# Splitting the value weights in halves and taking two value products per quarter in the first stage of an attention and expert kernel

### What does this kernel compute?

```python
xn = layernorm(x)                                  # 2048 x 512
q, k, v = xn @ Wq + bq, xn @ Wk + bk, xn @ Wv + bv # 16, 4 and 4 heads of 128
s = softmax(mask(rope(q) @ rope(k).T / 4)) @ v     # 4 query heads share a key head
s = s @ Wo + bo
logits = xn @ gate_w.T                             # 32 experts
scores = sqrt(softplus(logits))
chosen = top_k(scores + bias, 6)                   # at most 192 tokens an expert
y = sum_of_chosen_experts(xn) + shared_expert(xn)
out = x + s * silu(y)
```

### What was edited?

The value bias `bv` gets a semaphore of its own, so that GpSimd's splitting of it waits for this load and the constants, and no longer for two other small loads. ScalarE makes the high part of the value weights in two halves, after the second and the fourth transposed tile, where it made them in one piece ahead of the first. VectorE takes the rest of each half behind it, and the first value product waits for each half apart. FRONT has two value products per quarter for the first three quarters, so that 10 tiles of values are left for the time after the logits.

```diff
--- before.py
+++ after.py
@@ -132,6 +132,7 @@
 
         x_loaded = [sem(f"x_loaded{q}") for q in range(NG)]
         x_half_loaded, gw_loaded, bias_chain = sem("x_half_loaded"), sem("gw_loaded"), sem("bias_chain")
+        bv_loaded = sem("bv_loaded")
         gw_ready, one_ready = sem("gw_ready"), sem("one_ready")
         const_loaded, small_loaded, wv_loaded, rope_loaded, tok_loaded = (
             sem(n) for n in ("const_loaded", "small_loaded", "wv_loaded", "rope_loaded", "tok_loaded"))
@@ -160,7 +161,7 @@
         for t in range(NT):
             FRONT.append(("transpose", t))
             if t % 4 == 3:
-                if t + 1 < NT:
+                for _ in range(2 if t + 1 < NT else 0):
                     FRONT.append(("values", EARLY_V))
                     EARLY_V += 1
                 FRONT.append(("logits", t // 4))
@@ -217,7 +218,7 @@
             pool.memset(zero_u[:, :], 0).then_inc(zero_ready, 1)
 
             pool.wait_ge(const_loaded, 16)
-            pool.wait_ge(small_loaded, 48)
+            pool.wait_ge(bv_loaded, 16)
             first, second, unit = (cst[0:2, C_ID + k:C_ID + k + 1].to_broadcast([2, C]) for k in (0, 1, C_ONES - C_ID))
             bias_steps = [0]
 
@@ -238,6 +239,7 @@
             bias_rows(bv, top_row, bv_parts)
             pool.wait_ge(xt_ready, NT)
             pool.wait_ge(parts_ready, 1)
+            pool.wait_ge(small_loaded, 32)
             bias_rows(bo, top_row, bo_parts)
             pool.wait_ge(tok_loaded, 16)
             pool.wait_ge(table_cleared, 16)
@@ -270,7 +272,7 @@
         @block.scalar
         def _(act):
             act.dma_start(gw[:, :, :], ins["gate_w"]).then_inc(gw_loaded, 16)
-            act.dma_start(bv[:, :], ins["bv"].rearrange("a c -> (a c)").partition_broadcast(2)).then_inc(small_loaded, 16)
+            act.dma_start(bv[:, :], ins["bv"].rearrange("a c -> (a c)").partition_broadcast(2)).then_inc(bv_loaded, 16)
             act.dma_start(bo[:, :], ins["bo"].rearrange("a c -> (a c)").partition_broadcast(2)).then_inc(small_loaded, 16)
             act.dma_start(ebias[:, :], ins["ebias"].partition_broadcast(P)).then_inc(small_loaded, 16)
             act.dma_start(tok[:, :], ins["tok"]).then_inc(tok_loaded, 16)
@@ -284,6 +286,10 @@
                 act.wait_ge(xt_psum, t + 1)
                 nc.scalar.activation(xt_hi[:, :, t * P:(t + 1) * P],
                                      p_t[:, t % 2, :].rearrange("p (c n) -> p c n", c=NC), ACT.Copy).then_inc(xt_hi_ready, 1)
+                if t in (1, 3):
+                    half = slice(t - 1, t + 1)
+                    act.wait_ge(wv_loaded, 16)
+                    nc.scalar.activation(wv_hi[:, half, :], wv[:, half, :], ACT.Copy).then_inc(wv_hi_ready, 1)
                 if t % 4 == 3 and t + 1 < NT:
                     deviation(t // 4 + 1)
 
@@ -302,8 +308,6 @@
                 nc.scalar.activation(w_hi[:, b, :], w_raw[:, b, 0:C], ACT.Copy).then_inc(w_hi_ready, 1)
 
             deviation(0)
-            act.wait_ge(wv_loaded, 16)
-            nc.scalar.activation(wv_hi[:, :, :], wv[:, :, :], ACT.Copy).then_inc(wv_hi_ready, 1)
             do = {"transpose": transposed, "logits": logits, "values": value_rows}
             for what, at in FRONT:
                 do[what](at)
@@ -384,6 +388,7 @@
                 return last
 
             def rest_of_values(c):
+                dve.wait_ge(wv_hi_ready, c // 2 + 1)
                 v.tensor_tensor(wv_lo[:, c:c + 2, :], wv[:, c:c + 2, :], wv_hi[:, c:c + 2, :].bitcast(F32),
                                 ALU.subtract).then_inc(wv_ready, 1)
 
@@ -412,14 +417,12 @@
                     col = slice(t * P, (t + 1) * P)
                     v.tensor_tensor(xt_lo[:, :, col], p_t[:, t % 2, :].rearrange("p (c n) -> p c n", c=NC),
                                     xt_hi[:, :, col].bitcast(F32), ALU.subtract).then_inc(xt_ready, 1)
-                    if t == 1:
-                        dve.wait_ge(wv_hi_ready, 1)
-                        rest_of_values(0)
+                    if t in (1, 3):
+                        rest_of_values(t - 1)
                     if 0 < q < NG - 1:
                         dve.wait_ge(x_loaded[q + 1], 16)
                         last = statistics((t + 4,))
                 if q == 0:
-                    rest_of_values(2)
                     dve.wait_ge(gw_loaded, 16)
                     link(v.tensor_copy(gw_hi[:, :, :], gw[:, :, :]))
                     v.tensor_tensor(gw_lo[:, :, :], gw[:, :, :], gw_hi[:, :, :].bitcast(F32), ALU.subtract).then_inc(gw_ready, 1)
@@ -455,7 +458,7 @@
             link(v.tensor_tensor(ra, ra, rc, ALU.add))
             link(v.tensor_scalar(ra, ra, 0.5, None, ALU.mult))
             score = ra
-            dve.wait_ge(small_loaded, 48)
+            dve.wait_ge(small_loaded, 32)
             link(v.tensor_tensor(rb, score, ebias[:, :].unsqueeze(1).to_broadcast([P, NT, E]), ALU.add))
             for t in range(NT):
                 last = v.max(top[:, t, :], rb[:, t, :])
@@ -568,12 +571,12 @@
             def values(t):
                 a = slice(t * P, (t + 1) * P)
                 pe.wait_ge(xt_ready, t + 1)
-                if t == 0:
-                    pe.wait_ge(wv_ready, 2)
                 if t >= 2:
                     pe.wait_ge(v_evicted, t - 1)
                 out = p_v[:, t % 2, :]
                 for c in range(NC):
+                    if t == 0 and c % 2 == 0:
+                        pe.wait_ge(wv_ready, c // 2 + 1)
                     three_passes(nc, out, xt_hi[:, c, a], xt_lo[:, c, a], wv_hi[:, c, :], wv_lo[:, c, :], c == 0, False)
                 if t == 0:
                     pe.wait_ge(parts_ready, 1)
```

### What does the profiler show before the change?

How to read it: one execution, slowest core, us unless ns; L and a number is a source line. 1 busy time by engine, 2 the same in 40 slices (tenths; PEclk the granted TensorE clock), 3 DMA queues, 4 the chain that set the end, 5 groups by cost and what they waited for, 6 DMA issues and landing times.

```text
span 1921.8 us, 31238 instructions
## 1 busy us (share of the span) xinstructions
PE 1853.5 (96%) x10050; PEld 1543.8 (80%) x10050; DVE 1462.7 (76%) x2777; ACT 1135.9 (59%) x2413; POOL 711.0 (37%) x541
## 2 busy tenths in 40 slices
PE   6999999999999999999999999999999999999998
PEld 3678888778888878888888888788878888887776
DVE  7787787378888788888788887888876676666776
ACT  2345554266776676766676766666765777761221
POOL 1157721432110521212421105212116777547775
PEclk9999999999999999999999999999999999999999
DMA  6243333411221111211212211111315999987742
GB/s 238 94 129 118 121 119 107 140 63 43 74 69 46 50 56 45 86 53 39 61 39 78 67 47 53 52 49 34 94 56 171 310 307 304 311 275 267 277 166 81
DMA packets 139112, 230.17 MB, mean 120 GB/s; under 512 B 29937, under 2 KB 71025, under 8 KB 132472
## 3 DMA queue, kind: packets, MB, share of 16 engines
q1 hardware_dynamic: 61280, 137.22, 21.3%
q10 hardware_dynamic: 62872, 66.31, 10.9%
q0 software_dynamic: 14848, 25.26, 4.3%
HBM read 173.97 MB, written 67.31 MB: 126 GB/s over the span
## 4 chain that ended last, share of the span: by engine, by line
PE 83%; DVE 7%; DMA 5%; ACT 2%; issue 2%; POOL 0%; ACTq 0%; DVEq 0%; POOLq 0%; SPq 0%
PE banks L77 17%; PE banks L79 16%; PE banks L78 16%; PE banks L1064 11%; PE banks L1041 6%; PE banks L1043 6%; PE banks L1042 6%; PE banks L1353 4%; DVE head_out L1017 3%; DMA dn_raw<-in_wdn 2%; DMA inv_cols<-inverse_sums 2%; PE banks L1355 2%; PE banks L1131 1%; DMA rows_raw<-xn_rows,index 1%; DVE chunk_min L975 0%
## 5 line engine op out<-in xcount | busy, mean ns | idle before, releaser
L918 ACT ACTIVATE pt_hi<-banks 128x512 fp32r<-128x512 f32 (+3 forms) x640 | 342.4, 535 | 281.3 <-PE banks L1064 276.6
L999 DVE TENSOR_TENSOR pt_lo<-banks,pt_hi 128x512 fp32r<-128x512 f32 (+3 forms) x640 | 389.7, 609 | 107.3 <-ACT pt_hi L918 100.2
L904 ACT ACTIVATE prob<-banks,row_min 128x512 f32<-128x512 f32 (+3 forms) x640 | 397.2, 621 | 45.8 <-DVE row_min L992 33.7
L1064 PE MATMUL banks<-cst,prob 128*128 128x128 f32 x2176 | 342.8, 273 | 0.6 <-DVE pt_lo L999 0.6
L1064 PEld LDWEIGHTS banks<-cst,prob 128*128 128x128 f32 x2176 | 270.5, 141 | 59.4 <-DVE pt_lo L999 4.2
L811 POOL TENSOR_TENSOR left<-pair_raw,cst 128x512 fp32r<-128x512 f32 x64 | 83.3, 1302 | 616.4 <-PE banks L1043 606.1
L77 PE MATMUL banks<-pt_hi,bands 128*128 128x512 f32 (+3 forms) x640 | 284.7, 445 | 21.0 <-DVE head_out L1017 20.4
L975 DVE TENSOR_REDUCE chunk_min<-banks 128x1 f32<-128x512 f32 (+1 forms) x384 | 251.6, 655 | 44.8 <-PE banks L1043 29.0
L1041 PE MATMUL banks<-right,left 128*128 128x512 f32 (+3 forms) x640 | 238.3, 372 | 7.7 <-ACT prob L904 7.2
L79 PE MATMUL banks<-pt_hi,bands 128*128 128x512 f32 (+3 forms) x640 | 233.6, 365 | 0.0
L78 PE MATMUL banks<-pt_lo,bands 128*128 128x512 f32 (+3 forms) x640 | 233.6, 365 | 0.0
(11 more groups left out here) (220 smaller groups left out, 3826.0 us busy)
## 6 DMA issues: line engine op xcount, KB each, us to landing
pair_raw<-in_wgu SPq DMA_DIRECT2D x32, 1024.0 KB, 8.1
qk_heads<-t SPq DMA_DIRECT2D x80, 256.0 KB, 2.5
pair_raw<-qk_heads SPq DMA_DIRECT2D x80, 256.0 KB, 3.4
inv_cols<-inverse_sums ACTq DMA_DIRECT2D x64, 256.0 KB, 3.1
o_heads<-head_out ACTq DMA_DIRECT2D x64, 256.0 KB, 2.4
pair_raw<-o_heads SPq DMA_DIRECT2D x16, 1024.0 KB, 4.9
dn_raw<-in_wdn ACTq DMA_DIRECT2D x30, 512.0 KB, 6.8
expert_rows<-rows_out ACTq DMA_DIRECT2D x32, 384.0 KB, 4.4
```

The source lines that it names most:

```text
L904: nc.scalar.activation(prob[:, at:at + w], p_s[:, m % SRING, 0:w], ACT.Exp, bias=row_min[:, row % NRING:row % NRING + 1], scale=-1.0, accu ...
L918: nc.scalar.activation(pt_hi[:, m % PRING, x:TG], p_t[:, m % TRING, x:TG], ACT.Copy)\
L999: v.tensor_tensor(pt_lo[:, m % PRING, x:TG], p_t[:, m % TRING, x:TG], pt_hi[:, m % PRING, x:TG].bitcast(F32), ALU.subtract).then_inc(pt_re ...
L1064: last = nc.tensor.transpose(p_t[:, m % TRING, i * P:(i + 1) * P], prob[:, at:at + P], ident)
```

### How long did it take before?

| | |
|---|---|
| median of 3 runs | 1920.8 us (1920.01 to 1923.45) |
| the profiled execution, timed | 1923.72 us |
| span of its profile | 1921.8 us |
| TensorE matmuls busy | 1853.5 us, 96% of the span |
| VectorE busy | 1462.7 us, 76% |
| ScalarE busy | 1135.9 us, 59% |
| GpSimd busy | 711.0 us, 37% |
| granted TensorE clock, mean | 0.996 |

### Faster or slower?

New time over old: 1.0067, so slower.

The changed kernel takes 1934.39 us (median of 7 runs, 1929.42 to 1941.81) where the kernel before takes 1921.68 us (7 runs, 1917.13 to 1923.45): it is slower by 12.7 us, ratio 1.0067, 95% interval 1.0047 to 1.0086. The profiled execution took 1936.70 us with a span of 1934.9 us. The forecast was slower by 5.8 us, at 1926.6 with a range up to 1930. The times lie several us apart from one execution to the next, so differences of 2 or 3 us between two medians decide nothing here.

What follows compares the result with a forecast made beforehand. VectorE's routing was taken to bound the kernel: it starts about 7.0 us later, less 0.8 slack gives 6.2 us. The forecast was 1926.6 us, range 1922.5 to 1930.

Steps and rivals of the forecast that it cites:

- The path: From logits to second head: VectorE's routing, 54.2 us long, sets the time; TensorE has 0.8 us of slack, then waits.
- The rival: First quarter: earlier bias and smaller weight pieces gain over 7 us, time about 1919 us; no chance of its own given.
- The products moved ahead: Ahead of the logits: two of three more value products push the last logits back 6.74 us, 3.37 each.
- The first quarter: One added product is paid by 3.11 us of TensorE idle time; second-quarter transposes start near 29.2 instead of 28.96.
- The last quarter: Up to the routing's start: last logits move only by the added products, 6.74 us; no new wait was named.
- The clock: Denser quarters may give about 1.7 us back; new idle time ahead of the second head may cost as much.

### Why was the prediction wrong: right path, but a wait in the delay was missed?

The prediction said that the time would move with the start of the routing (VectorE's chain of small steps that picks the experts from the router's logits), and had five steps. They came to 6.2 us; its figure of 5.8 is 0.4 less than its own sum, without a reason given.

**The path.** It said that VectorE's routing, with 0.8 us of slack against TensorE, would set the start of the second of the query and key heads, and that TensorE would wait twice, at the positions that it computes for the routing and ahead of that head. This held. The routing stayed 54.2 us long, its start moved from 59.94 to 71.93 us, and TensorE waited 4.15 us ahead of the positions and 3.00 us ahead of the second head. With 8.7 us of steps added to the routing of the old kernel, and TensorE's work unchanged, the second head came 7.7 us later and the kernel took 10.8 us more (ratio 1.0048, interval 1.0031 to 1.0064). The rival, that a faster first quarter would make up for the late routing by over 7 us, had the sign right and not the size: with one product per quarter and the rest of the change the routing started 3.9 us earlier than in the old kernel.

**The products moved ahead.** Two of the three value products newly placed ahead of the router's logits were to push these back by 3.37 us each. They cost 3.35 each, read from the starts of the third and fourth quarters' transposes.

**The first quarter.** The third was to be paid by the idle time ahead of the first product: start near 16.9 us, next transposes at 29.2. They came at 18.68 and 29.95, the latter 0.75 us later than forecast. The prediction took the bias's own semaphore for harmless. It lets GpSimd start at 8.22 us, into VectorE's short steps of the normalization, and TensorE's first transposes came at 13.26 us instead of 10.63. With the bias waiting as before, they started at 10.28. Of the 1.75 us by which the first product came later than forecast, 1.0 came back in that product: its matmuls fell to 0.39 us after 22.24, and it took 5.12 us, where the old kernel's ran at 0.63 us almost throughout and took 6.11.

**The last quarter, the step that failed.** The prediction let the last logits move by the length of the products alone and had no term for a new wait there. From the transposes to the routing the stretch grew from 11.26 to 15.56 us. The old order put three value products ahead of the logits; the new one puts six there, and ScalarE copies each into one of four row buffers. The fifth and sixth value rows use row buffers 0 and 1 again, whose stores the sync engine issues only behind all normalized rows, at 54.12 us. ScalarE stood 8.13 us in front of the copy, the tiles' high parts stood behind it, and TensorE's transposes stopped for 3.95 us (1.10 before). Of the 4.30 us by which the stretch grew, 2.86 are this wait, and most of the rest is slower work behind it, at a granted clock of 0.64 for the stretch where it was 0.83 before. The old kernel had no such wait: only three rows came early, and the fifth, which first needs a buffer again, was copied at 66.62 us, behind the stores that were issued from 49.77 us on. The wait could have been read from the code and the trace of before: four buffers, six rows, and a store that stands behind others in an in-order queue. ScalarE's order made it worse: the third quarter's logits and the last tiles were held back by a copy that they do not need. The trace shows this order; the Trainium skill, "PSUM — Partial Sum Buffer", section "Engine vs sequencer instructions", states that ScalarE's queue is strictly first in, first out, and the trace agrees: nothing ran on ScalarE in these 8.13 us, though the third quarter's logits stood ready to be copied from about 56.4 us, 1.9 us before the wait ended.

**The clock.** The prediction hoped for about 1.7 us back from denser quarters and feared about as much from the idle time ahead of the second head, and its sum took both as nothing. In the changed kernel the last quarter gave nothing back. With the stores of the first two value rows issued earlier, which takes the wait away, the clock there stayed at 1.00, and the stretch was 1.3 us shorter than in the old kernel. The fear came true in some kernels and not in others. The second head of the changed kernel started at the high clock. With those two stores earlier it ran at a granted clock of 0.50 for its first 4.9 us, and by the last head 2.4 us more were lost than at the second; with the routing lengthened in the old kernel it was 2.2 us. The prediction also had TensorE without a gap behind that head. Both kernels have a pause of 3.61 us ahead of the attention, and in the changed kernel the matmuls behind it began at the low level of the clock, 1.2 instead of 2.4 GHz (0.76 us for the first, 0.47 before), which cost 1.3 us.

**The main cause.** The two value products per quarter make the kernel slower, not the other parts: alone in the old kernel they gave 1936.42 us against 1921.24 (ratio 1.0079, interval 1.0061 to 1.0097), and with one product per quarter the rest of the change gave 1918.88 us, which is not to be told from the old kernel (0.999, interval 0.9976 to 1.0003). They push the routing back by their own length and by the wait for row buffers: of the 11.99 us, 6.7 are the products of the second and third quarter, 4.3 the last quarter with the wait, 1.0 the first quarter. So the forecast's 6.2 us, with 4.3 for the last quarter and 0.75 for the first, give the 11.3 us by which the second head came late. Some 2 us more were lost from there to the start of the attention, which came 13.4 us late; the medians differ by 12.7.

The wait alone does not make up the whole miss. With it taken away by two earlier stores the kernel still took 1931.02 us, 9.8 more than the old one (ratio 1.0054, interval 1.0035 to 1.0073), though its second head came only 5.15 us late. By the start of the attention it was 8.5 us late, 2.4 of that from the second head on by the low clock told above. That is 4.9 us earlier than in the changed kernel, while the medians differ by 3.4. In the profiled execution, one of the two longest of six (1938.09 us, where four took 1929.17 to 1931.17), the expert stage, which no edit touched, took 6 us longer than in the old kernel's profile. How much of the last 2 us of any of these times is such a spread stays open.

### What carries over to other kernels?

Before filling an idle TensorE with later work, look for the chain that starts behind it: work taken forward lengthens the way to a chain on another engine as soon as that chain has no slack, and leaves TensorE idle later. Whoever produces rows earlier must check when their buffers come free, and in which queue the store that frees them stands. A copy that waits for such a store holds back everything behind it on its engine.

### What did the runs show of the hardware?

GpSimd's instructions hold up VectorE's even in tiny steps. The rows are those of the changed kernel, where GpSimd splits the bias while VectorE normalizes the first quarter. A VectorE step of 4 elements in each of 128 partitions that takes 0.16 us took 0.84 us and ended at 10.61 us, and the next but one took 0.90 us (0.17 alone) and ended at 11.74; the GpSimd instructions that ran beside them, of 512 elements in 2 partitions, ended at 10.58 and 11.70. Each VectorE step ended just behind the other engine's instruction. The step between, started in the gap of GpSimd's, took 0.16 us. The Trainium skill, "SBUF — State Buffer", section "Who interferes with whom", states that the two engines share a pair of ports as an exclusive lock, so that of two instructions that both want the pair the later one is blocked for the whole of the other; the trace agrees to some 0.04 us.

The granted clock is not settled by the length of the waits alone, as far as one profiled execution of each kernel shows. The last quarter had waits of 1.10 and 1.41 us on TensorE in the old kernel and in the changed one with two stores issued earlier; the clock fell to 0.83 in the first and stayed at 1.00 in the second. A wait of 2.64 us ahead of the second head was followed by the low clock with the earlier stores, and one of 3.00 us in the changed kernel was not.
